# Zipped vector chains, a new order of the first and last groups, and gates by sigmoid in a routed mixture-of-experts layer

**Trace summary.** One profiled execution on the slowest core, in us unless ns is written; L12 is line 12 of the kernel. 1 busy time (PEld: TensorE's weight loads), 2 busy tenths in 40 slices (PEclk: granted clock), 3 DMA queues, 4 the chain that ended last, 5 costly groups with the idle time before them and its releaser, 6 DMA issues.

```text
span 534.0 us, 14865 instructions
## 1 busy us (share of the span) xinstructions
PE 420.2 (79%) x4290; PEld 344.8 (65%) x4291; DVE 444.7 (83%) x1232; ACT 308.3 (58%) x777; POOL 213.4 (40%) x293
## 2 busy tenths in 40 slices
PE   2857888888585740099999999999998899999970
PEld 2333554655354630079999898988997888888860
DVE  5799888988689487099999999999999888888860
ACT  1436999887834500067666665666665566666630
POOL 5023333473564578303343334433444333333331
PEclk9979898988866555589999999999999999999985
DMA  7415443340232243322233223332233222222210
GB/s 229 134 40 170 150 138 134 132 167 17 89 149 76 108 162 119 101 65 77 77 98 94 79 74 80 97 87 75 78 99 92 77 72 72 70 71 71 65 37 0
DMA packets 48136, 51.02 MB, mean 96 GB/s; under 512 B 5454, under 2 KB 41759, under 8 KB 48082
## 3 DMA queue, kind: packets, MB, share of 16 engines
q1 hardware_dynamic: 39968, 33.17, 22.4%
q0 software_dynamic: 7040, 16.93, 8.5%
q10 hardware_dynamic: 1074, 0.23, 0.2%
HBM read 27.43 MB, written 24.70 MB: 98 GB/s over the span
## 4 chain that ended last, share of the span: by engine, by line
PE 38%; issue 20%; DVE 17%; POOL 12%; ACT 8%; DMA 2%; SPq 1%; DVEq 1%; POOLq 0%; ACTq 0%
POOL sorted_rows L522 9%; DVE xs L1053 5%; PE bank L1254 5%; PE bank L1270 5%; PE bank L1271 5%; PE bank L1273 5%; PE bank L1255 5%; PE bank L1256 5%; PE bank L1136 3%; DVE hT L1066 2%; PE bank L1266 2%; PE bank L1240 2%; DVE a L1071 1%; ACT xn L614 1%; ACT h2T L623 1%
## 5 line engine op out<-in xcount | busy, mean ns | idle before, releaser
L543 POOL DMA_INDIRECT out_dram<-tg,midx x92 | 106.3, 1156 | 199.1 <-DVE tg L1074 185.1
L704 ACT ACTIVATE xs<-bank,bcols 128x256 f32<-128x256 f32 x368 | 139.7, 490 | 32.4 <-PE bank L1256 32.1
L1270 PE MATMUL bank<-w2hi,xs 128*128 x736 | 122.7, 220 | 0.0
L1271 PE MATMUL bank<-w2hi,w2f 128*128 x736 | 122.7, 220 | 0.0
L1055 DVE TENSOR_TENSOR w2f<-xs 128x1024 f16<-128x1024 f32 x92 | 112.8, 1226 | 3.2
L1273 PE MATMUL bank<-w2lo,xs 128*128 x736 | 101.8, 220 | 0.0
L1254 PE MATMUL bank<-xh,w1hi 128*128 128x256 f16 x368 | 101.4, 276 | 0.3 <-ACT xs L704 0.3
L1255 PE MATMUL bank<-xl,w1hi 128*128 128x256 f16 x368 | 101.3, 275 | 0.0
L1256 PE MATMUL bank<-xh,w1lo 128*128 128x256 f16 x368 | 101.3, 275 | 0.0
L522 POOL DMA_INDIRECT sorted_rows<-pay,idx x64 | 68.0, 1063 | 43.8 <-DVE idx L925 25.7
L1271 PEld LDWEIGHTS bank<-w2hi,w2f 128*128 128x128 f16 x736 | 72.5, 99 | 0.0
(11 more groups left out here) (222 smaller groups left out, 708.0 us busy)
## 6 DMA issues: line engine op xcount, KB each, us to landing
xs<-sorted_rows SPq DMA_DIRECT2D x46, 260.0 KB
xs<-sorted_rows SPq DMA_DIRECT2D x47, 128.0 KB, 2.5
sorted_rows<-padt SPq DMA_DIRECT2D x10, 582.0 KB, 5.2
w2f<-in_L_ffn_w_dram SPq DMA_DIRECT2D x4, 512.0 KB, 3.8
xs<-in_L_ffn_w_dram SPq DMA_DIRECT2D x4, 512.0 KB, 4.0
xs<-in_L_attn_x_dram SPq DMA_DIRECT2D x3, 512.0 KB, 8.5
out_dram<-tg,midx POOLq DMA_INDIRECT x92, 3.1
sorted_rows<-pay,idx POOLq DMA_INDIRECT x64, 2.6
```

The costliest lines, as they stand in the source:

```text
L543: pool.indirect_dma_start(out_rows, bass.IndirectOffsetOnAxis(midx[k][:, t:t + 1], 0), yout[k][:, t, :], None, bounds_check=TOK - 1, oob_i ...
L704: ins = act.activation(hf[e][:, cc, :], bank[2 * e + cc // 2][:, (cc % 2) * TW:(cc % 2 + 1) * TW], ACT.Relu, bias=bcols[n % 2][:, e * HC + ...
L1270: pe.matmul(o[t], hh[n % 2][e][:, cc, t * P:(t + 1) * P], whi, start=False, stop=False)
L1271: pe.matmul(o[t], hl[n % 2][e][:, cc, t * P:(t + 1) * P], whi, start=False, stop=False)
```

**Timings so far.**

- time, median of 3 runs: 537.64 us (537.08 to 537.89)
- the profiled execution's own time: 535.87 us, with a span of 534.0 us
- busy in the span: PE, DVE, ACT, POOL: 420.2, 444.7, 308.3, 213.4 us
- mean granted TensorE clock: 0.889 of full speed
- the expert loop (245 to 500 us): PE busy, DVE busy: 243.0 of 255 us, 240.0 of 255 us
- before it (140 to 200 us): PE busy, DVE busy: 35.6 of 60 us, 42.4 of 60 us

**Reference program.**

```python
h = _layernorm(x) * (1 + ca) + sa
g = sigmoid(h @ Wg.T + bg)
a = sigmoid(h @ Wd.T + bd)
v = h @ Wv.T + bv
h = scan((1 - a) * v, a)                    # h_t = a_t * h_{t-1} + (1 - a_t) * v_t
x = x + ga * (h * g)
h = _layernorm(x) * (1 + cb) + sb
probs = softmax(h @ gate_w.T + gate_b)      # 8 experts
topk_vals, topk_idx = top_k(probs, 2)       # not renormalized
y = sum over the two experts of  prob * (relu(h @ w1[e] + b1[e]) @ w2[e] + b2[e])
x = x + gb * y
```

**Patch.**

- The sizes of the supergroups become 3, 3, 3, 3, 2, 2, and the turns in which they are chosen, placed and scattered are set anew (`CHOOSE_IN`, `PLACE_IN`, `SCATTER_IN`); `choose` and `pair_rows` become one.
- VectorE's functions become generators that yield after each operation, and a routing chain is issued operation by operation between the operations of the norms and statistics of the same turn (`along`, `finish`). Some buffers are doubled for it (`OH`, the small columns).
- ScalarE computes the gates by sigmoid directly, where it had tanh of half the argument and a second pass `0.5 * t + 0.5`; the exponentials of the softmax are made on VectorE as s / (1 - s) of a sigmoid s.
- The programs of the last groups on ScalarE, VectorE and TensorE are put in another order.
- Ahead of the expert loop, the low halves of the weights are computed in quarters, between the first tiles' work, and start only when GpSimd has issued all scatters (`scatters_made`).

```diff
-SGS = (3, 4, 3, 2, 2, 2)
+SGS = (3, 3, 3, 3, 2, 2)
...
-CHOOSE_IN = {6: 0, 10: 1, 13: 2, 14: 3}
-PAIR_IN = {7: 0, 11: 1, 13: 2, 15: 3}
-PLACE_IN = {8: 0, 12: 1, 14: 2}
-NORM2_IN = [()] * 2 + [(g,) for g in range(NG - 5)] + [(NG - 5, NG - 4), (NG - 3,), (NG - 2,), (NG - 1,), ()]
-MOD2_IN = [()] * 3 + [(g,) for g in range(NG - 5)] + [(NG - 5, NG - 4), (NG - 3,), (NG - 2,), (NG - 1,)]
-TURNS = NG + 2
+CHOOSE_IN = {6: 0, 9: 1, 12: 2, 14: 3}
+PLACE_IN = {7: 0, 10: 1, 13: 2, 15: 3}
+SCATTER_IN = {7: ((0,), ()), 8: ((1, 2), ()), 10: ((3, 4), ()), 11: ((), (5,)), 13: ((6, 7, 8), ()), 15: ((9, 10, 11), ())}
+NORM2_IN = [()] * 2 + [(g,) for g in range(NG - 5)] + [(NG - 5, NG - 4), (NG - 3,), ()]
+MOD2_IN = [()] * 3 + [(g,) for g in range(NG - 5)] + [(NG - 5, NG - 4), (NG - 3,)]
...
 
-            waiting = []
             for turn in range(NG):
+                before, behind = SCATTER_IN.get(turn, ((), ()))
+                for g in before:
+                    scatter(g)
                 for n, (end, _, _) in enumerate(BATCHES):
                     if end == turn and n not in QUICK:
                         scales(n)
-                if turn in PLACE_IN:
-                    waiting += range(FIRST[PLACE_IN[turn]], LAST[PLACE_IN[turn]] + 1)
-                for g in waiting[:2]:
+                for g in behind:
                     scatter(g)
-                waiting = waiting[2:]
-            for g in waiting + list(range(FIRST[max(PLACE_IN.values()) + 1], NG)):
+            for g in range(FIRST[NSG - 2], NG):
                 scatter(g)
+            pool.sem_inc(scatters_made, 1)
...
-                act.activation(a[k][:, :], bank[2][:, :], ACT.Tanh, bias=bhalf[:, 1:2], scale=0.5
-                               ).then_inc(z_used, 1)
...
-                act.wait_ge(z_used, 3 * g + 1)
-                act.activation(a[k][:, :], a[k][:, :], ACT.Copy, bias=0.5, scale=0.5).then_inc(gates_ready, 1)
                 act.wait_ge(z_ready, 3 * g + 3)
-                act.activation(tg[k][:, :], bank[1][:, :], ACT.Tanh, bias=bhalf[:, 0:1], scale=0.5
-                               ).then_inc(z_used, 1)
+                act.activation(tg[k][:, :], bank[1][:, :], ACT.Sigmoid, bias=bcol[:, 0:1]).then_inc(z_used, 1)
...
-                act.activation(Ex[:, 0:n, :], L[:, 0:n, :], ACT.Exp)
-                act.activation(small["em2"][:, 0:n], small["m2"][:, 0:n], ACT.Exp).then_inc(e_ready, 1)
+                act.activation(Ex[:, 0:n, :], L[:, 0:n, :], ACT.Sigmoid).then_inc(e_ready, 1)
...
+                if turn == NG - 1:
+                    normalize2(NG - 2)
                 for g in MOD2_IN[turn]:
                     payload(g)
+                if turn == NG - 1:
+                    modulate2(NG - 2)
                 copy_gb(turn)
+                if turn == NG - 1:
+                    payload(NG - 2)
                 if 3 <= turn < 3 + NP:
                     w_high(turn - 3, w2_in, w2f, w2hi, w2_hi)
                 if NG - NP <= turn:
                     w_high(turn - (NG - NP), w1_in, w1f, w1hi, w1_hi)
-                if turn in CHOOSE_IN and turn < NG - 2:
+                if turn in CHOOSE_IN:
                     exps(CHOOSE_IN[turn])
-            exps(NSG - 3)
-            modulate2(NG - 2)
-            payload(NG - 2)
             normalize2(NG - 1)
+            exps(NSG - 2)
             modulate2(NG - 1)
             payload(NG - 1)
-            exps(NSG - 2)
...
+            def along(work, beside):
+                for _ in work:
+                    next(beside, None)
+            def finish(beside):
+                for _ in beside:
+                    pass
...
-                dve.wait_ge(gates_ready, g + 1)
+                dve.wait_ge(z_used, 3 * g + 2)
...
-                dve.scalar_tensor_tensor(out=r[k][:, :], in0=tg[k][:, :], scalar=1.0, in1=hs[:, :],
-                                         op0=ALU.add, op1=ALU.mult).then_inc(r_ready, 1)
+                dve.tensor_tensor(r[k][:, :], tg[k][:, :], hs[:, :], ALU.mult).then_inc(r_ready, 1)
...
-            def pair_rows(sg):
...
+                Exs, rests, em2 = Ex[:, 0:n, :], rest[:, 0:n, :], Ex[:, 0:n, E]
+                done = marked(dve.tensor_scalar(rests, Exs, -1.0, 1.0, ALU.mult, ALU.add))
+                yield
+                dve.wait_ge(dve_step, done)
+                done = marked(dve.reciprocal(rests, rests))
+                yield
+                dve.wait_ge(dve_step, done)
+                done = marked(dve.tensor_tensor(Exs, Exs, rests, ALU.mult))
+                yield
+                dve.wait_ge(dve_step, done)
+                done = marked(dve.tensor_reduce(m["s"], Ex[:, 0:n, 0:E], AX_X, ALU.add))
+                yield
+                dve.wait_ge(dve_step, done)
...
-            for g in range(NG):
+            for g in range(NG - 1):
                 scan(g)
-                if g == 0:
-                    stats1(4, 5)
-                    variances(2)
-                if 0 < g < NG - 3:
-                    normalize(g + 3)
+                beside = iter(())
+                if g in PLACE_IN:
+                    beside = place_rows(PLACE_IN[g])
+                elif g in CHOOSE_IN and g < NG - 2:
+                    beside = choose(CHOOSE_IN[g])
+                if g < 2:
+                    finish(normalize(g + 2))
+                elif g < NG - 3:
+                    along(normalize(g + 3), beside)
+                residual(g)
+                along(stats2(g), beside)
                 if g == 0:
                     dve.wait_ge(setup_pe, PE_ROUTE)
                     dve.tensor_copy(b1col[:, :], bank[6][:, 2 * E:2 * E + E * HC])
                     dve.tensor_copy(gwT[:, :], bank[6][:, 0:E]).then_inc(setup_dve, 1)
                     signed_clamp(modr[:, :], gbsg[:, :], gbab[:, :], bank[5][0:B, 0:D]).then_inc(setup_dve, 1)
+                    finish(stats1(4))
+                    finish(stats1(5))
+                    finish(variances(2))
                 if g == 1:
                     dve.wait_ge(b2_in, 16)
                     dve.wait_ge(iota_done, 1)
@@ -972,28 +1058,28 @@
                     step(dve.tensor_copy(b2v[0], bstage[:, :]))
                     dve.tensor_tensor(b2v[1], bstage[:, :], b2v[0], ALU.subtract).then_inc(setup_dve, 1)
                 if g + AHEAD < NG:
-                    stats1(g + AHEAD)
-                if g == NG - 1:
-                    pair_rows(NSG - 3)
-                residual(g)
-                if g == 0:
-                    normalize(3)
+                    along(stats1(g + AHEAD), beside)
+                if g == NG - 2:
+                    beside = choose(CHOOSE_IN[g])
                 for n, (end, _, _) in enumerate(BATCHES):
                     if end == g > 0:
-                        variances(n)
-                if g in CHOOSE_IN and g < NG - 2:
-                    choose(CHOOSE_IN[g])
-                if g in PAIR_IN and g < NG - 1:
-                    pair_rows(PAIR_IN[g])
-                if g in PLACE_IN:
-                    place_rows(PLACE_IN[g])
-                if g == NG - 2:
-                    choose(NSG - 3)
-            place_rows(NSG - 3)
-            for sg in (NSG - 2, NSG - 1):
-                choose(sg)
-                pair_rows(sg)
-                place_rows(sg)
+                        along(variances(n), beside)
+                if g == 1:
+                    finish(normalize(4))
+                finish(beside)
+            scan(NG - 1)
+            beside = place_rows(NSG - 3)
+            along(range(8), beside)
+            residual(NG - 1)
+            beside = chain(beside, choose(NSG - 2))
+            along(stats2(NG - 1), beside)
+            along(variances(len(BATCHES) - 1), beside)
+            finish(beside)
+            finish(place_rows(NSG - 2))
+            finish(choose(NSG - 1))
+            finish(place_rows(NSG - 1))
 
...
+            def w_low(n, f, hi, lo, done):
+                piece = slice(n * E * H // 4, (n + 1) * E * H // 4)
+                ins = dve.tensor_tensor(lo[:, piece], f[:, piece], hi[:, piece], ALU.subtract)
+                if n == 3:
+                    ins.then_inc(done, 1)
             dve.wait_ge(w1_hi, E * H // WP)
-            dve.tensor_tensor(w1lo[:, :], w1f[:, :], w1hi[:, :], ALU.subtract).then_inc(w1_split, 1)
+            dve.wait_ge(w2_hi, E * H // WP)
+            dve.wait_ge(scatters_made, 1)
             biases(0, 0)
+            for n in range(4):
+                w_low(n, w1f, w1hi, w1lo, w1_split)
             x_low(0, 0)
-            dve.wait_ge(w2_hi, E * H // WP)
-            dve.tensor_tensor(w2lo[:, :], w2f[:, :], w2hi[:, :], ALU.subtract).then_inc(w2_split, 1)
+            w_low(0, w2f, w2hi, w2lo, w2_split)
+            w_low(1, w2f, w2hi, w2lo, w2_split)
+            x_low(0, 1)
+            w_low(2, w2f, w2hi, w2lo, w2_split)
+            w_low(3, w2f, w2hi, w2lo, w2_split)
+            biases(0, 1)
+            split(0, 0)
             for it in range(PEEL):
```

(180 more changed lines are left out.)

87 lines of the change are left out of this document (48 added, 39 removed).

**Outcome.** Faster: a run takes 2.8% less time than it did.

| | before | after |
|---|---|---|
| time, median of 4 runs | 537.36 us | 522.04 us (520.41 to 522.53) |
| ratio, with its 95% interval | | 0.9717 (0.9683 to 0.9751) |
| span of the profiled execution | 534.0 us | 520.0 us |
| busy: PE, DVE, ACT, POOL | 420.2, 444.7, 308.3, 213.4 us | 412.6, 441.3, 300.5, 211.4 us |
| mean granted TensorE clock | 0.889 | 0.906 |

A forecast was written before the change was run, and what follows sets the result against it. The end follows the placing of the fourth supergroup's rows and the scatters behind it. Rows 18 us earlier, less 5 us of added scatters, plus 3.7 from a slow one: about 17, with small gains 19, so 519 us (509 to 529).

The forecast's parts named there:

- the waits in front of the logits: Turns before the scatters: ScalarE waits 5.82 and 4.56 us for TensorE, held before the logits; early reading saves 8 of 10.4 us.
- the gate pass: ScalarE's second pass over the gates costs 0.52 us per turn; dropping it saves about 5 us over some ten turns.
- the closed gaps: Gaps closed in the zipped chains may give 5 us.
- the order of the last groups: Placing the fourth supergroup waited 3.79 us for its ranks, which now come first on TensorE; counted as 4 us gained.
- The three operations of s / (1 - s): Three operations added per placement; counted as a cost of about 4 us.
- The strongest way to the other side: Held-back norms, a VectorE wait inside a zipped chain and late low weights eat the gains: about 545 us; slower 0.06.
- The scatters ahead of the scales: Scatters issued ahead of GpSimd's scales hold back the norms; part of the slower case, no size of its own.
- The low weights behind the last scatter: Low weights come after the last scatter, ahead of the expert loop; 3 us of cost in the slower case.
- The added scatters: Behind the fourth supergroup's rows, 28 scatters of 1.27 us replace 24: 5 us more, but 3.7 us of a slow one goes.

**Why the prediction was right in its sum, and not in its terms.**

It forecast 519 us (509 to 529); measured were 522.04 us, from 537.36 us. Right was the frame: the loop starts when the last scatter has landed, and the end follows the placing of the fourth supergroup's rows. Their first scatter came 15.1 us earlier (18 forecast), the last scatter ended 12.6 us earlier (about 17 forecast), and the time fell by 15.3 us. That the sum came so close is in part luck: the waits in front of the logits and the gate pass, 13 us together, were counted higher than the runs show, and the closed gaps and the order of the last groups, 9 us together, lower.

The main cause is the zipping of the routing chains into the turns. Zipping means that a chain of small dependent operations on VectorE is issued one by one between other operations of the turn. With the chains in one piece again at the end of their turns, and all else of the change left in, the kernel took 537.35 us, as long as before; 11.5 us of that are seen in the seven turns that have a chain, and as VectorE's waits for other engines did not grow there (11.3 us, where the changed kernel has 12.5), it is VectorE's own time. The prediction gave the closed gaps 5 us. Unzipped, the last group's scan starts at 175.41 us, 8.4 us later than before the change, and zipped at 161.73 us, 5.3 us earlier: without the zipping, the rest of the change makes VectorE's turns longer. Why by 8.4 us was not tested; the three operations that make s / (1 - s) take 1.41 us in one placing, and in three placings they would be 4.2 of it, an estimate. VectorE is the busiest engine of these turns (103.1 of the 120 us from 42 to 162 us in the changed kernel, TensorE 96.3, ScalarE 94.2). A pair of a 128x96 operation of a chain and a statistics of 128x128 takes 0.36 us zipped and 0.50 us apart.

The second cause is the order of the last groups, for which 4 us were counted, from the wait for the ranks alone. From the last scan to the fourth supergroup's first scatter it took 18.3 us before and 8.5 us after: the placing now also stands ahead of the last residual, statistics and variances. With that order alone put back on VectorE and TensorE the kernel took 527.85 us, 5.8 us more. The two causes add up to more than the gain, because each is taken from the changed kernel, and unzipped the new turns are slower than the old.

The step that failed is the first and largest term: 8 of the 10.4 us in which ScalarE waited for TensorE, which stood in front of the logits. Reading the logits early in the kernel before took away the first and larger of the two, TensorE's 7.77 us in turn 13; that turn was 0.3 us shorter, and the time was 538.24 us, against 537.02 us for the kernel before on that chip. TensorE stood in the shadow of VectorE, which in the same turn waited 4.50 us for a buffer: the rows that wait to be scattered lie in a ring of ten slots, and GpSimd had not yet sent the group that held the slot. With one slot more in the kernel before the time was 532.89 us, 3.2 us less. In the changed kernel that group is scattered from 119.6 us on, not from 137.5 us, because its rows are placed two turns earlier, and VectorE's wait in turn 13 is 0.84 us, for TensorE. The second of the two waits, in the next turn, was not settled: there the early reading made VectorE itself wait 4.03 us for the logits, and the turn grew by 3.6 us.

The second gate pass was counted at 5 us and is worth about one in the changed kernel: put back as a copy, it gave 523.27 us, which the intervals do not tell from 522.04. In the kernel before ScalarE was busy for 19.7 of the 20 us from 60 to 80 us; what the pass cost the end there was not measured.

The three operations of s / (1 - s) were counted at 4 us; without them, and with Exp in their place, the kernel took 519.11 us, about 3 us less. As far as this can be told from runs whose intervals overlap, this part of the change costs time.

The strongest way to the other side named three things. The scatters ahead of the scales did hold the norms back, by 4.82 us on ScalarE; with the scales first that wait was 0.24 us and the time 523.60 us, no better, because VectorE's turn 12 became 2.8 us longer. The low weights behind the last scatter cost nothing: from the end of the last scatter to ScalarE's first copy of a tile it was 6.7 us before and 6.5 us after. The added scatters cost 2.6 us net of the slow one (33.8 us for 24, 36.4 us for 28), against 1.3 forecast.

Not tried: zipping in the old order alone, the unzipped kernel with Exp, which would tell how much of the 8.4 us is s / (1 - s), and the logits read early in turn 13 alone.

**What to carry to other kernels.**

Before a wait on a busy engine is counted as a gain, look what the engine that releases it was waiting for in the same turn: here TensorE's 7.77 us hid a 4.50 us wait of VectorE for a buffer. Where one engine paces the work with chains of small dependent operations, issue them between operations of another chain, one by one, before taking work off its neighbours. And for work that ends in a long serial queue, order the last groups so that the queue's next input is made first, ahead of everything that only later entries need.

**What the runs showed of the hardware.**

A small operation on VectorE that depends on the one before it costs more in a chain than between other operations. In the changed kernel an operation of 128x96 and a statistics of 128x128 take 0.36 us as a pair; with the chain in one piece they take 0.29 and 0.21 us. The page "VectorE: DVE Perf Modes" of the Trainium skill, section "The DRAIN you can't avoid", says of eight copies, with or without a semaphore after each, that "the semaphore costs nothing extra here", and that a next operation that is not held back starts before the one in front of it has drained. The rows agree with the second for operations of this size: with another operation between two dependent ones, the pair is 0.14 us shorter.

Exp and tanh ran side by side in the kernel before with one table load in the whole execution; Exp and sigmoid together needed eight. The groups of instructions by line for ACT (busy us, mean ns, idle time before), first of the kernel before and then of the run with Exp put back:

```profile
L562 ACT ACT_TABLE_LOAD x1 | 1.3, 1283 | 2.3 <-issue 2.3
```

```profile
L654 ACT ACT_TABLE_LOAD x4 | 5.1, 1283 | 0.1
...
L610 ACT ACT_TABLE_LOAD x3 | 3.8, 1283 | 0.1
...
L577 ACT ACT_TABLE_LOAD x1 | 1.3, 1283 | 2.3 <-issue 2.3
```

The page "ScalarE: Activation LUTs" of the Trainium skill, section "Table sets: the hidden batching unit", lists exp with tanh in one set and sigmoid in another; these rows agree. The Trainium skill's section "What ACT_TABLE_LOAD costs" adds a drain of about 1380 ns to each load, which the rows do not show: the Exp starts 1.29 us behind its load's start.

A long VectorE operation held one of GpSimd's scatters for nearly its whole length, and cutting it into quarters cut the delay. The timelines of DVE in the kernel before, and in the changed kernel:

```profile
208.81 4.43 DVE L1080 TENSOR_TENSOR w1lo<-xs,w1hi 128x4096 f16<-128x4096 f32 x1 [0.97 <-DVE drop L1035]
```

```profile
198.38 4.68 DVE L1168 TENSOR_TENSOR w1lo<-xs,w1hi 128x1024 f16<-128x1024 f32 x4
```

Beside the one operation of 4.43 us a scatter took 4.69 us, 3.7 more than its neighbours; beside four of 1.17 us the slowest took 1.96 us, 1.0 more. So it is in all nine kernels: the slowest of these scatters takes 4.69 to 4.71 us in the three with the one operation, and 1.96 or 1.97 us in the six with quarters. The wait for GpSimd to have issued all scatters did not keep them apart: VectorE went on at 198.05 us, and five scatters start later than that first quarter in the profile.

A reciprocal is dear by the element: 0.83 us for 128x108 and 0.23 us for 128x12, about 6 ns for each of the 96 more, where a multiplication of 128x108 took 0.27 us in all.
